# Group-norm statistics taken three units ahead, and the averages and two short chains moved within the unit

**Profiler page.** How to read it: one execution, slowest core, us unless ns; L and a number is a source line. 1 busy time by engine, 2 the same in 40 slices (tenths; PEclk the granted TensorE clock), 3 DMA queues, 4 the chain that set the end, 5 groups by cost and what they waited for, 6 DMA issues and landing times.

```text
span 1093.0 us, 32329 instructions
## 1 busy us (share of the span) xinstructions
PE 950.8 (87%) x13824; PEld 660.2 (60%) x13824; DVE 940.9 (86%) x1989; ACT 659.1 (60%) x1186; POOL 805.5 (74%) x388
## 2 busy tenths in 40 slices
PE   0889889889889889889889889889889889899897
PEld 0556656566656566556566566656566566666564
DVE  5798898898898898898898898898898898898873
ACT  3565665665765665765665765665755655755661
POOL 0377777777777777777777777777777777777787
PEclk9999999999999999999999999999999999999999
DMA  9599999999999999999999999999999999999744
GB/s 356 215 348 351 339 346 340 344 345 348 344 346 339 348 344 347 342 344 343 348 344 347 344 343 337 350 353 337 350 338 339 348 353 340 344 345 336 278 170 203
DMA packets 60624, 362.73 MB, mean 332 GB/s; under 512 B 7105, under 2 KB 11329, under 8 KB 60481
## 3 DMA queue, kind: packets, MB, share of 16 engines
q1 hardware_dynamic: 60480, 360.67, 90.4%
HBM read 184.49 MB, written 176.16 MB: 330 GB/s over the span
## 4 chain that ended last, share of the span: by engine, by line
DVE 51%; PE 34%; issue 14%; DMA 1%; DVEq 0%; SPq 0%; POOLq 0%; POOL 0%; ACT 0%
DVE moments L228 33%; PE conv L378 31%; DVE t L284 13%; PE averages L345 3%; DVE scratch L261 1%; DVE scratch L266 1%; DVE rstd L271 1%; DVE rstd_raw L257 1%; DMA x<-x_in 1%; DVEq L283 0%; DVE shift L276 0%; POOLq L57 0%; POOL x L462 0%; SPq L123 0%; DVE square_sum L252 0%
## 5 line engine op out<-in xcount | busy, mean ns | idle before, releaser
L462 POOL TENSOR_TENSOR x<-x,t 128x896 f32<-128x896 f32 x384 | 805.3, 2097 | 283.0 <-DVE t L284 282.9
L378 PE MATMUL conv<-g,weights 64*64 64x448 f32 (+1 forms) x12288 | 938.2, 450 | 18.8 <-DVE t L284 18.8
L378 PEld LDWEIGHTS conv<-g,weights 64*64 64x64 f32 x12288 | 631.2, 133 | 277.3 <-issue 114.1
L199 ACT ACTIVATE g<-x,shift,rstd 128x336 f32<-128x336 f32 x1024 | 580.8, 661 | 161.5 <-DVE shift L276 161.5
L284 DVE SCALAR_TENSOR_TENSOR t<-conv,bias_plus_one,g 128x896 f32<-128x896 f32 x384 | 439.5, 1145 | 118.9 <-PE conv L378 118.9
L228 DVE BATCH_NORM_STATS2 moments<-x 128x6 f32<-128x336 f32 x1024 | 447.7, 496 | 4.2 <-DMA x<-x_in 4.2
L192 ACT ACTIVATE std<-averages,eps 128x16 f32<-128x16 f32 x64 | 17.6, 275 | 235.5 <-PE averages L345 235.5
L345 PE MATMUL averages<-moments,matrices 64*64 64x16 f32 x1024 | 49.6, 209 | 113.9 <-DVE moments L228 113.7
L345 PEld LDWEIGHTS averages<-moments,matrices 64*64 64x64 f32 x1024 | 45.3, 136 | 144.6 <-DVE moments L228 121.0
L186 ACT ACTIVATE weights<-taps,tap_scale 128x504 f32<-128x504 f32 x96 | 61.4, 705 | 0.0
L345 PEld LDWEIGHTS averages<-square_sum,matrices 64*64 64x64 f32 x512 | 40.4, 133 | 2.9 <-DVE square_sum L252 2.0
(11 more groups left out here) (10 smaller groups left out, 5.9 us busy)
## 6 DMA issues: line engine op xcount, KB each, us to landing
x<-x_in SPq DMA_DIRECT2D x192, 896.0 KB, 7.9
out<-x SPq DMA_DIRECT2D x192, 896.0 KB, 4.9
taps<-taps_in SPq DMA_DIRECT2D x32, 252.0 KB, 8.0
matrices<-matrices_in SPq DMA_DIRECT2D x1, 64.0 KB, 4.1
masks<-masks_in SPq DMA_DIRECT2D x1, 1.5 KB, 3.9
alpha<-alpha_in SPq DMA_DIRECT2D x1, 0.5 KB, 4.2
bias<-bias_in SPq DMA_DIRECT2D x1, 0.5 KB, 5.1
```

Source lines behind the costliest of these rows:

```text
L199: last = nc.scalar.activation(g[:, u % G_SLOTS, :, b, 1:1 + PATCHES], x[:, u % X_SLOTS, :, b, :], ACT.Identity, scale=rstd[:, u % 2, b:b + ...
L378: return nc.tensor.matmul(conv[pair % PSUM_PAIRS][into * HALF:(into + 1) * HALF, j, :, first:last], weights[inputs, u // UNITS_PER_GROUP % ...
L462: nc.gpsimd.tensor_tensor(xp, xp, tp, ALU.add).then_inc(pair_added, 1)
```

**Old kernel.**

- median of 3 runs: 1094.95 us (1094.72 to 1095.02)
- profiled execution, its time / its span: 1094.77 us / 1093.0 us
- TensorE matmul busy: 950.8 us (87%)
- VectorE busy: 940.9 us (86%)
- GpSimd busy: 805.5 us (74%)
- ScalarE busy: 659.1 us (60%)
- DMA queue q1, share of 16 engines: 90.4%
- HBM traffic over the span: 330 GB/s
- chain that ended last, by engine: DVE 51%, PE 34%, issue 14%, DMA 1%

**Task.**

```
v    = group_norm(x, 32 groups, eps=1e-5)      # mean and variance per image and group
conv = depthwise_conv_5x5(v, kernel, SAME)
gate = conv * alpha + bias
out  = x + gate * v + v
```

**Change tried.** In the loop over units VectorE takes the statistics of unit u + 3 only, all 16 images between the six gates of unit u. Before, images 0 to 8 of a unit were taken in one unit and images 9 to 15 in the next. The first short chain moves from behind gate 3 to behind gate 1, the second from behind gate 5 to behind gate 4. On TensorE the averages of the means move from around pair 4 to around pair 1, and the averages of the squares from around pair 0 of the next unit to around pair 4 of the same one. The instructions in the loop stay the same ones.

```diff
@@ -307,36 +307,38 @@
                 newton_correction(u)
                 correct_rstd(u)
                 find_shift(u)
-            statistics(2, range(0, 9))
+            statistics(2, range(UNIT_IMAGES))
 
             for u in range(UNITS):
                 near, far = u + 2, u + 3
                 gate(u, 0)
-                if near < UNITS:
-                    statistics(near, range(9, 12))
+                if far < UNITS:
+                    statistics(far, range(0, 3))
                 gate(u, 1)
-                if near < UNITS:
-                    statistics(near, range(12, 16))
-                gate(u, 2)
-                if far < UNITS:
-                    statistics(far, range(0, 2))
-                gate(u, 3)
                 if near < UNITS:
                     subtract_mean(near)
                     square_offsets(near)
                     sum_squares(near)
+                if far < UNITS:
+                    statistics(far, range(3, 5))
+                gate(u, 2)
+                if far < UNITS:
+                    statistics(far, range(5, 8))
+                gate(u, 3)
+                if far < UNITS:
+                    statistics(far, range(8, 11))
                 gate(u, 4)
-                if far < UNITS:
-                    statistics(far, range(2, 5))
-                gate(u, 5)
-                if far < UNITS:
-                    statistics(far, range(5, 9))
                 if near < UNITS:
                     invert_root(near)
                     newton_product(near)
                     newton_correction(near)
                     correct_rstd(near)
                     find_shift(near)
+                if far < UNITS:
+                    statistics(far, range(11, 13))
+                gate(u, 5)
+                if far < UNITS:
+                    statistics(far, range(13, 16))
 
         @block.tensor
         def _(pe):
@@ -440,15 +442,15 @@
                     average_squares(u, half)
             for u in range(UNITS):
                 for p in range(PAIRS):
-                    if 2 <= u + 1 < UNITS and p == 0:
-                        average_squares(u + 1, 0)
+                    if u + 2 < UNITS and p == 1:
+                        average_means(u + 2, 0)
                     if u + 2 < UNITS and p == 4:
-                        average_means(u + 2, 0)
+                        average_squares(u + 2, 0)
                     convolve(u * PAIRS + p)
-                    if 2 <= u + 1 < UNITS and p == 0:
-                        average_squares(u + 1, 1)
+                    if u + 2 < UNITS and p == 1:
+                        average_means(u + 2, 1)
                     if u + 2 < UNITS and p == 4:
-                        average_means(u + 2, 1)
+                        average_squares(u + 2, 1)
             convolve(UNITS * PAIRS)
 
         @block.gpsimd
```

**Outcome.** Run time went up by 22.4%.

| | before | after |
|---|---|---|
| median | 1094.84 us (1093.43 to 1095.02, 4 runs) | 1340.27 us (1336.70 to 1342.32, 4 runs) |
| profiled execution, time / span | 1094.77 / 1093.0 us | 1341.98 / 1340.2 us |
| granted TensorE clock, mean | 0.998 | 0.846 |
| one unit in the middle | 16.44 us | 20.48 us |

The ratio after to before is 1.2242 (95% interval 1.2209 to 1.2274): the kernel is 245 us slower, where 85 us more were forecast. The loop accounts for nearly all of it: from the first averages of the means in the loop to the last, its 61 units take 1245.2 us (42.62 to 1287.81) instead of 1003.2 us (47.00 to 1050.19). Of the 61, 58 take about 20.48 us; the first three take 20.16, 17.77 and 19.41 us.

The account below looks back on a forecast made before the run. VectorE's 14.8 us of work plus 2.9 us waiting for a convolution bound each unit at 17.7 us; 1.3 to 1.6 us more in 61 units added 79 to 98 us, predicting 1180 us, range 1165 to 1193.

Parts of the forecast that it names:

- the closed cycle of waits: Per loop unit: 14.8 us of VectorE work in a row plus 2.9 us waiting for one convolution, 17.7 us.
- the small waits that were added to the sum: VectorE's waits for TensorE behind gates 0 and 3, which may add 0.1 to 0.3 us to a unit.
- 1 us less was expected: At the kernel's end, where the last units carry no statistics, the loss would be perhaps 1 us less.
- such a handover: From the end of the statistics to gate 0, across pair 1's convolution: 2.9 us, read from the old trace.
- the 2.30 us of one gate and three statistics: TensorE's wait at the averages of the means, ahead of pair 1's convolution: 2.30 us instead of 1.41 us.
- The step behind it: Gate 5 can't start until pair 0's convolution, TensorE's last work, has ended; TensorE's wait was put at 2.30 us.
- What was called off the path: The other moves, chains with slack and an earlier scale and shift, were said to lie off the deciding waits.

**Why the prediction was right about the direction and wrong about the time.**

The main cause: the averages of the means stand directly behind the convolution of pair 0, but need statistics that VectorE takes only after gating what that convolution completes. TensorE must stand 3.27 us in every unit, its granted clock falls from 1.00 (2.4 GHz) to 0.50 (1.2 GHz) in nearly all of them, and the next convolution, for which VectorE waits, runs at half clock (30 matmuls in 4.72 us instead of 2.49). Of the 245 us lost, about 84 come from the closed cycle of waits and 161 from the clock: with 12 matmuls in the wait whose results are not used, and the order of the waits as it was, the clock averaged 0.998 and the kernel took 1178.96 us instead of 1340.27.

- **The closed cycle was right.** The prediction had VectorE's 14.8 us of work plus 2.9 us of waiting for one convolution, 17.7 us a unit, and 1180 us in all. The one early unit of the changed kernel that kept its clock took 17.77 us, VectorE waited 2.91 us there, and the kernel with the wait filled, with 2.91 us at every filled handover, took 1178.96 us. That this lies within 2 us of 1180 is in part luck: the small waits that were added to the sum did not come, and some 2 us more were lost at the two ends of the kernel, where 1 us less was expected.
- **The step that failed: "In the old trace such a handover took from the end of the statistics, 507.42, to the gate at 510.33, 2.9 us".** The sum took 2.9 us for this handover, the time from the end of the statistics until the convolution behind them lets the next gate start, and took the clock to stay as it was, without a reason. The 2.9 us were measured at a granted clock of 1.00, behind a wait of TensorE of 1.41 us. Behind 3.27 us the clock was 0.50 and the handover took 5.3 us (509.52 to 514.86). This term, 2.4 us too small, and some 0.3 us that VectorE now waits at gate 1, make the 2.70 us by which the unit is longer than its full-clock form. 58 of the 61 units lost that much, some 157 us, which is nearly all of the 161.
- **TensorE's wait was put too low, and the prediction's own sum said so.** It took the 2.30 us of one gate and three statistics. But its unit of 17.7 us, less the 14.72 us that TensorE was busy in a unit before, leaves 3.0 us of standing; at full clock the changed kernel's unit holds 17.77 - 14.50 = 3.27 us, and all of it falls in one place. The step behind it was that gate 5 starts when the convolution of pair 0 ends. In the trace gate 5 begins 0.84 us later (506.31 to 507.15), because VectorE is still at the two statistics ahead of it.
- **A wait near the forecast 2.30 us can cost clock too.** With four extra matmuls in the wait, so that 2.5 us of standing were left, the clock still fell in 24 of 61 units, and the kernel took 1218.15 us in its one run, above the predicted 1165 to 1193 us. Whether 2.30 us would have done so is not shown.
- **What was called off the path was off it.** Statistics three units ahead and the new places of the two chains leave no loss: with the averages of the means alone moved from pair 1 to pair 2 the kernel took 1026.60 us, 6.2% less than before, since TensorE then convolves pair 1 while VectorE does gate 5 and the statistics, and its wait falls to 0.83 us.

The Trainium skill, page "TensorE: Matmul & The Clock Gate", section "HAM oscillation — how this bites in real kernels", describes the pattern: a loop that makes TensorE wait in each turn can lose the clock in each turn, and start every next burst at half clock. The trace agrees on the pattern, with 0.50 granted behind the wait in unit after unit and 1.00 again at the unit's end. The waits that the section speaks of are longer than these: here 3.27 us did it in nearly every unit and 2.5 us in 24 of 61, and the measurement decides. The prediction could have carried the clock as a rival with a price. An estimate: one pair's convolution, 2.4 us in the trace before (from one pair's start at 507.62 to the next at 510.06), takes some 4.8 us at half clock, and 2.4 us x 61 = 146 us on top of 1180 gives 1326 us, near the 1340 measured.

**What to carry to other kernels.**

When a schedule makes two engines hand over in a closed cycle, subtract each engine's work from the cycle's length: what is left is how long it stands, and if all of it falls in one place on TensorE, read the granted clock behind it and see whether another engine waits for just the work done there. Where an engine's next step needs a result that another engine can only begin when the first engine's last piece is done, put at least one independent piece of work between the two; here one pair's distance was worth 314 us (1340.27 to 1026.60). Filling a wait that can't be avoided with matmuls that are thrown away can pay, as it did here with 161 us, but moving the wait paid nearly twice as much.

**What the runs showed of the hardware that was not expected.**

- Matmuls whose results are not used made a kernel 12% faster, 1340.27 to 1178.96 us, by keeping the granted clock at 1.00.
- The same wait does not always have the same effect: after 3.26 us the clock stayed at 1.00 once, near the start, and then fell in unit after unit; after 2.5 us it fell in 24 units of 61 and not in the others; after the 1.41 us of the kernel before, the mean clock was 0.998.
- Once at 0.50, the clock did not return as soon as TensorE worked again: it was busy at 0.50 from 509.58 to about 515.1, over the whole convolution of pair 1.
- The fall need not come while TensorE stands: in two handovers it came about 1 us after TensorE had begun to work again (from 447.62 and from 80.55, with means of 0.82 from 448 to 449 and 0.77 from 81.5 to 82, then 0.50).
